# Two graph layers and their feed-forward stages on one core: a new order in the sort, a joined loop in the shared expert, experts' hidden blocks in halves

## What was changed

In the sort: W0 comes as four loads of 1 MB straight into the memory of its low part, VectorE makes the low parts (four in step 0, four in step 1), the lists' clearing comes behind these loads, and VectorE waits for dst alone at the start. The ranks are spread (0,4), (4,11), (11,20). The first products wait for each piece's low part and not for all. Four blocks of `to_row` are made by one instruction, ScalarE copies both halves of z, the columns' second half comes before the quantised block's copy, the ring has six buffers, and 26 columns are left for the last step. Summing, quantising and scores come one step later, and there is one step less. The four lists have buffers of their own.

In the shared expert: each step takes the attention sums and statistics of one pair, and each pair has its own root; the second weight is split in step 1.

In the experts: the hidden block is in two PSUM banks and goes in halves, ScalarE scales before gelu, VectorE alternates low parts, shifts and splits, the biases are loaded behind the first weights and waited for only where they are used, and rw1 is read as 8 KB per partition (row p*8+c in partition p), so the transposes take columns c, c+8, c+16 and so on.

```diff
-RING = 4
-RANK_STEPS = ((0, 7), (7, 14), (14, NT))
+RING = 6
+RANK_STEPS = ((0, 4), (4, 11), (11, NT))
-SORT_STEPS = NT + 4
-SHARED_ROOTS = {1: (0, 2), 2: (2, 6), 4: (6, 12), 7: (12, NT)}
-SHARED_STATS = {0: (0, 1, 2), 1: (3, 4, 5), 2: (6, 7, 8), 3: (9, 10, 11), 4: (12, 13, 14), 5: (15, 16, 17), 6: (18, 19)}
+SORT_STEPS = NT + 3
+LAST_PLACED = 26
...
@@ sort, sync
-            for c in range(KD):
-                load_chunk(c)
-                if c == 1:
-                    load_tile(1)
-                    sp.wait_ge(zeros_ready, 1)
-                    for k in range(LISTS):
-                        sp.dma_start(g.lists[k].rearrange("(p t) k -> p (t k)", p=P), zero).then_inc(lists_clear, 16)
+            for k in range(KD // 2):
+                sp.dma_start(w_raw[:, 2 * k:2 * k + 2, :], w0_rows[2 * k:2 * k + 2].rearrange("c p n -> p c n")).then_inc(w_raw_in[k], 16)
+            load_tile(1)
+            sp.wait_ge(zeros_ready, 1)
+            for k in range(LISTS):
+                sp.dma_start(g.lists[k].rearrange("(p t) k -> p (t k)", p=P), zero).then_inc(lists_clear, 16)
...
             for k in range(LISTS):
                 sp.wait_ge(scattered[k], 16 * (SCATTERED // LISTS))
-                if k == 3:
-                    sp.wait_ge(merge_used, 1)
                 sp.dma_start(list_of[k], ...
...
@@ sort, gpsimd
-            for c in range(KD):
-                pool.wait_ge(raw_in[c % 2], 16 * (c // 2 + 1))
-                pool.wait_ge(w_split, c + 1)
-                q.tensor_tensor(w_lo[:, c, :], raw[:, c % 2, :], w_hi[:, c, :].bitcast(F32), ...
...
@@ sort, scalar, in each step
-                for m in quant_in(s):
-                    ... s_.copy(out, src).then_inc(quant_kept, 1)
-                to_columns(columns[len(columns) // 2:])
+                n = tile_of(s, 2)
+                if n is not None:
+                    act.wait_ge(z_ready, 2 * n + 1)
+                    at_least(act, stored[n % 2], n // 2 * 16)
+                    s_.copy(zout[:, n % 2, 0:HALF], z[:, 0, :]).then_inc(z_copied, 1)
+                to_columns(columns[len(columns) // 2:])
+                for m in quant_in(s):
+                    ... s_.copy(out, src).then_inc(quant_kept, 1)
...
@@ sort, vector
+            def low_parts(first, last):
+                for c in range(first, last):
+                    dve.wait_ge(w_high, c // 2 + 1)
+                    dve.wait_ge(w_raw_in[c // 2], 16)
+                    v.tensor_tensor(w_lo[:, c, :], w_raw[:, c, :], w_hi[:, c, :].bitcast(F32), ALU.subtract).then_inc(w_low, 1)
...
-                    for k in range(4):
-                        ins = v.tensor_scalar(to_row[e, j % RING, k, :], iota_r[e, :], at_row[e, j:j + 1], held[k],
-                                              ALU.is_equal, ALU.mult)
+                    v.scalar_tensor_tensor(out=to_row[e, j % RING], in0=iota_r[e].unsqueeze(1).to_broadcast([EP, 4, P]),
+                                           scalar=at_row[e, j:j + 1],
+                                           in1=held[e, j, :].unsqueeze(2).to_broadcast([EP, 4, P]),
+                                           op0=ALU.is_equal, op1=ALU.mult).then_inc(to_row_ready, 1)
...
@@ shared expert, vector
             for s in range(STEPS):
+                ahead, normed, turning, ending = (pair_of(s, lag) for lag in range(4))
+                if ahead is not None:
+                    sums(ahead * GT)
+                if turning is not None:
+                    low(turning, 0)
+                if normed is not None:
+                    shifts(normed)
+                if ending is not None:
+                    add(ending, 0)
+                if turning is not None:
+                    low(turning, 1)
+                if ending is not None:
+                    add(ending, 1)
+                if ahead is not None:
+                    moments(ahead * GT)
+                    sums(ahead * GT + 1)
+                    moments(ahead * GT + 1)
+                if s < 2:
+                    low_part(s)
...
@@ experts, sync
-                             g.rw1.rearrange("e (c p) f -> p (e c) f", p=P)[:, bass.ds(e * KD, KD), :]).then_inc(m.raw1_in, 16)
+                             g.rw1.rearrange("e (p c) f -> p e c f", p=P)[:, bass.ds(e, 1), :, :].rearrange("p e c f -> p (e c) f")).then_inc(m.raw1_in, 16)
...
@@ experts, tensor
-                                             rows[:, k, q, c * P:(c + 1) * P], g.ident[:])
+                                             rows[:, k, q, :].rearrange("p (n c) -> p c n", c=KD)[:, c, :], g.ident[:])
...
-                    at_least(pe, m.act_ready, it.i)
-                    expert_hidden(t, hidden, w1_hi[:, k], w1_lo[:, k], hi, lo).then_inc(m.hidden_ready, 1)
+                    for c in range(EH // P):
+                        at_least(pe, m.act_ready, 2 * (it.i - 1) + c + 1)
+                        cols = slice(c * P, (c + 1) * P)
+                        split_products(t, hidden[:, c, 0:GT * P], lambda n: (w1_hi[:, k, n, cols], w1_lo[:, k, n, cols]),
+                                       lambda n: (hi[:, n, :], lo[:, n, :]), KD).then_inc(m.hidden_ready, 1)
...
@@ experts, vector
-                    whole = act_out[:].rearrange("p (m n) -> p m n", m=2)
-                    st.link(v.tensor_copy(h_hi[:], whole))
-                    split_vector(v, h_lo[:], whole, h_hi[:], m.split_ready)
+                    split_hidden(it.i, 0)
+                    split_hidden(it.i, 1)
...
 def placed_in(s):
-    upto = lambda k: PLACED * k // (SORT_STEPS - FIRST_PLACED)
+    if s == SORT_STEPS - 1:
+        return range(PLACED - LAST_PLACED, PLACED)
+    upto = lambda k: (PLACED - LAST_PLACED) * k // (SORT_STEPS - 1 - FIRST_PLACED)
```

More of the change, by code:

```diff
@@ L394, in _, with root @@
             act.wait_ge(pool_ready, 3)
-            for c in range(KD):
-                act.wait_ge(raw_in[c % 2], 16 * (c // 2 + 1))
-                s_.copy(w_hi[:, c, :], raw[:, c % 2, :]).then_inc(w_split, 1)
+            s_.activation(warm[:], g.eps[:], ACT.Sqrt, bias=g.eps[:, 0:1])
+            def root(n):
+                k = n % 2
+                act.wait_ge(mv_ready, n + 1)
+                s_.activation(std[:, k:k + 1], mv[:, k, 1:2], ACT.Sqrt, bias=g.eps[:, 0:1]).then_inc(std_ready, 1)
+            for k in range(KD // 2):
+                act.wait_ge(w_raw_in[k], 16)
+                s_.copy(w_hi[:, 2 * k:2 * k + 2, :], w_raw[:, 2 * k:2 * k + 2, :]).then_inc(w_high, 1)
+                if k == 1:
+                    root(0)
             def apart(j):
@@ L492, in places @@
                 late = slice(SCATTERED, EC)
+                dve.wait_ge(edges_in, 32)
+                v.tensor_copy(payload[e, :, 2], w_in[e])
+                v.tensor_copy(payload[e, :, 0], src_in[e])
+                dve.wait_ge(in_row_ready, 1)
+                st.done(v.scalar_tensor_tensor(out=payload[e, :, 1], in0=bucket[e], scalar=-float(P),
+                                               in1=payload[e, :, 1], op0=ALU.mult, op1=ALU.add))
                 dve.wait_ge(v_done, st.n)
@@ L1553, in _ @@
             for s in range(STEPS):
-                for n in SHARED_STATS.get(s + 1, ()):
-                    load(n)
+                if pair_of(s + 1, 0):
+                    load(2 * s + 2)
+                    load(2 * s + 3)
                 i = pair_of(s, 1)
@@ L1760, in _ @@
                     split_vector(v, rw_lo[:], rw[:], rw_hi[:], m.w_low)
+                if turning is not None:
+                    split_hidden(turning, 0)
+                    split_hidden(turning, 1)
             dve.wait_ge(m.logits_turned, 1)
@@ L1998, in _ @@
         def _(sp):
-            with nc.allow_non_contiguous_dma(reason="two thousand parameters"):
-                for c in range(2):
-                    sp.dma_start(all_bias1[:].rearrange("p (e m) -> p m e", m=2)[:, c, :],
-                                 g.rb1.rearrange("e (m p) -> m p e", p=P)[c]).then_inc(m.small_in, 16)
             for i in range(PG):
@@ L2112, in body @@
                                      scale=g.sorted_prob[:, n:n + 1]).then_inc(m.y_scaled, 1)
+                it = item(1)
+                if it:
+                    k = it.i % 2
+                    e = act.value_load(g.expert[0:1, it.i:it.i + 1], min_val=0, max_val=EXPERTS - 1)
+                    if it.i == 0:
+                        act.wait_ge(m.bias1_in, 32)
+                    s.copy(bias1[:, k, :], all_bias1[:, bass.ds(e * 2, 2)]).then_inc(m.bias1_ready, 1)
+                    act.wait_ge(m.bias1_ready, it.i + 1)
+                    for c in range(2):
+                        act.wait_ge(m.hidden_ready, 2 * it.i + c + 1)
+                        at_least(act, m.split_ready, 2 * (it.i - 1) + c + 1)
+                        s.activation(act_out[:, c, :], hidden[:, c, 0:GT * P], ACT.Gelu, bias=bias1[:, k, c:c + 1]).then_inc(m.act_ready, 1)
             in_turn(PG, body, 2)
```

320 lines of the change are left out of this document (159 added, 161 removed).

## The program it belongs to

```python
x = x + gnn0(layernorm(x))          # support = x@W; sum over edges of support[src] * edge_weight at dst
x = x + ffn0(layernorm(x))          # LN, ternary w1 (512x1024), gelu, LN, ternary w2
x = x + attention(layernorm(x))     # 4 heads: z = x@W[h], softmax over each node's edges, weighted sum of z[src]
x = x + moe(layernorm(x))           # shared expert + top 2 of 8 experts
# moe: probs = softmax(x@router_w + router_b); top 2
#   shared = gelu(x@sw1 + sb1) @ sw2 + sb2                 (hidden width 256)
#   expert e = (gelu(x@rw1[e] + rb1[e]) @ rw2[e] + rb2[e]) * prob
```

## Baseline

| | us |
|---|---|
| median of 3 runs | 3326.59 (3323.59 to 3332.73) |
| the profiled execution | 3324.29 |
| its span | 3322.5 |
| PE busy | 2863.1 (86%) |
| DVE busy | 2527.7 (76%) |
| POOL busy | 1646.5 (50%) |
| ACT busy | 1554.2 (47%) |
| DMA | 609.65 MB, mean 183 GB/s |

### Profiler output for the unedited kernel

One profiled execution on the slowest core, in us unless ns is written; L12 is line 12 of the kernel. 1 busy time (PEld: TensorE's weight loads), 2 busy tenths in 40 slices (PEclk: granted clock), 3 DMA queues, 4 the chain that ended last, 5 costly groups with the idle time before them and its releaser, 6 DMA issues. The chain is left out here.

```text
span 3322.5 us, 50656 instructions
## 1 busy us (share of the span) xinstructions
PE 2863.1 (86%) x13830; PEld 2231.5 (67%) x13830; DVE 2527.7 (76%) x5674; ACT 1554.2 (47%) x3033; POOL 1646.5 (50%) x1489
## 2 busy tenths in 40 slices
PE   2988949999997999998998899999998685499996
PEld 1777834444444779777776688888886574478875
DVE  6756859999997673277777899999999765467664
ACT  2544523333334525233333577777775331255553
POOL 2788517666664562577774444444443220033332
PEclk9999979999998995899999899999999797699999
DMA  4433269999992031111111688787777431499996
GB/s 142 123 78 85 75 233 340 351 351 353 348 340 98 1 130 48 21 22 28 21 22 27 211 261 261 260 261 261 260 260 239 144 148 68 165 284 282 280 289 170
DMA packets 218766, 609.65 MB, mean 183 GB/s; under 512 B 42043, under 2 KB 80306, under 8 KB 218494
## 3 DMA queue, kind: packets, MB, share of 16 engines
q0 software_dynamic: 135040, 429.23, 41.1%
q1 hardware_dynamic: 83582, 178.63, 15.7%
HBM read 522.69 MB, written 84.86 MB: 183 GB/s over the span
## 5 line engine op out<-in xcount | busy, mean ns | idle before, releaser
L629 POOL DMA_INDIRECT g_rows<-z_rows,edge_src x704 | 703.5, 999 | 623.3 <-PE g_totals L1403 313.8
L1066 POOL DMA_INDIRECT shared<-el_rows,edge_src x352 | 336.2, 955 | 171.8 <-issue 107.0
L670 ACT ACTIVATE g_scaled_hi<-g_rows,edge_weight_sorted 128x1024 fp32r<-128x1024 f32 x176 | 202.7, 1152 | 370.4 <-DMA g_rows<-z_rows,edge_src 363.9
L684 PE MATMUL g_sums<-g_rows,g_share 128*128 128x512 f32 x704 | 332.5, 595 | 37.7 <-DMA g_rows<-z_rows,edge_src 37.7
L1396 PE MATMUL g_sums<-g_rows,g_share 128*128 128x256 f32 x1408 | 349.8, 392 | 0.0
L1348 ACT ACTIVATE g_scaled_hi<-g_rows,g_factor 128x256 fp32r<-128x256 f32 x704 | 299.9, 496 | 4.2 <-DMA g_rows<-z_rows,edge_src 2.0
L326 POOL DMA_INDIRECT edge_list<-payload,row_i x196 | 245.9, 1254 | 102.6 <-issue 58.2
L1472 DVE SCALAR_TENSOR_TENSOR g_scaled_lo<-g_rows,g_factor,g_scaled_hi 128x256 fp32r<-128x256 f32 x704 | 293.3, 478 | 1.4 <-ACT g_scaled_hi L1348 1.3
L1396 PEld LDWEIGHTS g_sums<-g_rows,g_share 128*128 128x128 f32 x1408 | 256.1, 192 | 28.0
L1251 DVE TENSOR_REDUCE t_largest<-t_masked 128x4 f32<-128x512 f32 x352 | 231.8, 685 | 51.6 <-PE t_masked L1133 45.2
L705 DVE SCALAR_TENSOR_TENSOR g_scaled_lo<-g_rows,edge_weight_sorted,g_scaled_hi 128x1024 fp32r<-128x1024 f32 x176 | 225.8, 1283 | 46.2 <-ACT g_scaled_hi L670 43.4
(11 more groups left out here) (390 smaller groups left out, 7805.9 us busy)
## 6 DMA issues: line engine op xcount, KB each, us to landing
e_raw<-in_L_ffn_rw_dram SPq DMA_DIRECT2D x56, 1024.0 KB, 7.0
g_rows<-z_rows,edge_src POOLq DMA_INDIRECT x704, 5.7
z_rows<-z_zout SPq DMA_DIRECT2D x20, 512.0 KB, 3.5
x_rows<-x_all SPq DMA_DIRECT2D x20, 512.0 KB, 2.6
z_rows<-t_zout SPq DMA_DIRECT2D x20, 512.0 KB, 2.7
s_x<-x_rows SPq DMA_DIRECT2D x20, 512.0 KB, 4.5
xn_rows<-s_rows SPq DMA_DIRECT2D x10, 1024.0 KB, 6.6
z_x<-in_x_dram SPq DMA_DIRECT2D x19, 512.0 KB, 4.0
```

The source lines that it names most:

```text
L629: pool.indirect_dma_start(out=r.rows[:, slot, :], out_offset=None, in_=table, in_offset=bass.IndirectOffsetOnAxis(ap=g.src[:, i * GT + q:i ...
L684: nc.tensor.matmul(sums[:, k, h, :], share[:, k, :], r.rows[:, k * GT, h * HALF:(h + 1) * HALF], start=True, stop=False)
L1066: pool.indirect_dma_start(out=g.edge_el[:, n, :], out_offset=None, in_=g.el, in_offset=bass.IndirectOffsetOnAxis(ap=g.src[:, n:n + 1], axi ...
```

## Expected

Sort bound by TensorE, a third of the shared expert waiting, experts by TensorE or DMA. Sort -55, shared expert -25, experts -32 make -112 from 3326.6, rounded to 3216 us; range 3190 to 3268.

## On the chip

Run time went down by 3.7%.

The changed kernel takes 3201.51 us (median of 8 runs, 3198.57 to 3206.44), the one before 3325.54 in the same runs. The ratio is 0.9625, 95% interval 0.9615 to 0.9636: 124 us less. The forecast was 3216, in a range of 3190 to 3268. The direction and the range held; the point was 14.5 us too high. That it came this near is in part luck: two stages gained 18 us more than forecast and the third 10 us less, so the errors partly cancel.

A forecast was written before the change was run, and what follows sets the result against it.

The forecast's parts named there:

- Sort, start: Sort's start: direct W0 loads and VectorE's low parts bring step 4 about 16 us earlier, first product at 42.5.
- Sort, quantising steps: Eight sort steps with quantisation: columns ahead of the copy and a ring of six cut 20.9 to 16.9 us, 32 us.
- Sort, plain steps: Eleven other sort steps: fewer columns per step save 0.5 us each, 5.5 us in all.
- Sort, group tiles: Sort step with the group tiles: VectorE builds four blocks of a column in one instruction, 3 us saved.
- Sort, end: Sort's end: 26 columns, 28.6 us, hide beside a 35 us load; scatters cost nothing unless slipping over 25 us.
- the fourth list: Sort's end: this list no longer waits for the first merge, 2 us saved, between 0 and 5.
- Shared expert: Shared expert: 15.3 us a step instead of 17.9, 21 us, plus 5 in step 0; 25 us taken.
- Experts, groups: Routed experts: hidden halves remove TensorE's wait, 8 KB packets relieve DMA; groups fall from 14.89 to 13.95 us, 24 us.
- rival B: DMA still bounds experts at 14.6 a group, and the shared stage has a VectorE meeting; 3244 us, chance 0.20.
- rival A: Experts: the strided read doubles a transpose of 8, 2.1 us a group, +48 us, so 3264; chance 0.13.
- Experts, start and end: Routed experts: waiting later for the bias gains 6 us at the start; scaling ahead of gelu gains 4 at the end.
- Clock: Sort: 3.5 us taken back in case TensorE's clock is granted at 1.2 GHz after the 10 us standstill.

The follow-up runs named there:

- x4: Changed kernel with ScalarE copying the turned quantised block ahead of the second half of the columns again, ring of six kept: 3228.85 us.
- x5: Changed kernel with a ring of four instead of six for the placing columns, ScalarE's order as changed: 3203.96 us.
- x11: Changed kernel with rw1 in 1 KB packets, plain transposes, first column placed in step 4 instead of 3, and 34 columns left to the sort's end: 3182.03 us.
- x7: Changed kernel with the whole shared expert's stage as it was before the change: 3234.99 us.
- x1: Changed kernel with rw1 in 1 KB packets again and transposes reading 128 elements side by side, hidden halves kept: 3185.96 us.
- x9: Changed kernel with rw1's 8 KB packets kept but transposes reading side by side, so the experts' result is not the reference's: 3201.67 us.
- x2: Changed kernel with gelu, split and first product waiting for the whole hidden block as before, 8 KB pieces kept: 3227.1 us.
- x3: Changed kernel whose scatter of the experts' results writes rows plainly, leaving out the addition to what is there: 3172.12 us.
- x10: x1 with rw2 also loaded as two loads of 512 KB in 2 KB packets instead of one with 4 KB packets: 3228.8 us.
- x6: Changed kernel with W0's low parts made by GpSimd again instead of VectorE, straight behind ScalarE's high parts, no ring: 3205.91 us.

## Review

### Why the prediction came out as it did

**Sort, start: mechanism right, 4 us too little.** Step 4 was to come 16 us earlier and came 20.4. VectorE had dst at 4.45, not at 7, and its low parts take 1.15 us each; the first product was put at 42.5 and came at 38.6, the first scatter at 67 and came at 64.4. The standstill of some 10 us ahead of the first placement is there with 11.5.

**Sort, quantising steps: right.** 16.9 forecast, 16.4 measured, no wait for `to_col` over 0.2. x4 shows that the order is the cause (20.4 with it undone, 20.9 before); the ring of six, which the forecast named beside it, has no share (x5).

**Sort, plain steps: 0.5 us forecast, 1.1 measured.** "worth 0.75 x 0.69" priced the column that a step loses as one of those that run without a wait. It is the third one of the first half, which always waited for its `to_col`: it took 1.10 us, as those at the end do. Seven whole steps gave 7.8 us and the tail behind the last of them 0.6, where eleven were to give 5.5.

**Sort, group tiles: 3 us forecast, 1.6 measured.** The wait for `to_row` went only from 5.7 to 5.0 us. It comes from the chain that builds the group tiles ahead of it, not from building the blocks.

**Sort, end: cover held, barely.** From the load of x to the first gather it was 46.5 us and is 47.2, so the 2 us of the fourth list don't show either. The columns at the end finish at 398.2, ten before the lists land at 408.3. x11 shows what is next: with x 12.6 us earlier the scatters limit. They "cost nothing unless they slip by over 25 us" was too generous; they end near 390, the gather comes 18.5 us behind that or 47 behind x's load, and so they limit as soon as x starts before 362.

**Shared expert: step right, count of the gain short.** 15.3 us per step forecast, 15.2 measured in seven of nine (15.45 in the mean), no meeting with GpSimd that costs more. But "9 steps x 2.3" has a slip in it, as 17.9 - 15.3 is 2.6, and the nine steps of before were not 17.9 each: the first took 22.3, outside the eight that were averaged (the earlier trace rows begin at step 2). 165.9 us became 139.0, -26.9 and not -21; the start gave 6 for the 5 forecast. x7 confirms the sum.

**Experts, groups: this is the step that failed.** "I take 13.95, nearer to TensorE's sum as part of the packets' time is queueing": it is 14.46, so 10 us were gained and not 24, near the 14.6 of rival B's first half. The term at fault is the price of the 8 KB packets. "1.2 us less per group at best, 0 at worst" had only a gain in it, and they cost 0.2 to 0.7 us (x1 and x11 against x9 and the changed kernel). Their own time did fall: 128 x 316 ns against 1024 x 54 is 0.9 us less of each engine. But the 4 KB packets of rw2 rose from a mean of 189 to 221 ns, 0.5 us more, and the loads took longer to land. That a term of a sum of packet times falls does not say that the sum's stage gets shorter. The argument about queueing itself held: with the same packets as before, x1 has 13.79 us per group and x11 14.16, on both sides of the 13.95, though the packets of before added up to 14.8 us of each engine. TensorE's sum was off as well, without harm to the forecast: not 13.65 but 13.17, since a wait that shows as 1.24 to 1.62 costs 1.8 (15.00 in x2 against 13.17 in x3). The single buffer for each raw weight, by which the landing of a load stands in the chain, is in the prediction for rw1 alone: "its low part now ends near 9.5 us of the group, the load took 6.9, and ScalarE reads it at 15.8". But 9.5 + 6.9 is 16.4, so by its own numbers the load would be late in every group, and it allowed 2 us for that in the whole stage. Then the landing grew to 9.0. How much of the 8 KB packets' cost goes by that way is open.

**Experts, rival A: no.** The strided read does slow a weight load, from 141 to 193 ns, which is the direction of the rule of the Trainium skill that the prediction cites ("Advanced Engine Details and Errata", "SBUF Cachelines"). But a set of 8 transposes, from its first start to that of the next product, takes 0.82 us where it takes 0.79 with plain reads (medians of the changed kernel and x9), so the two sets of a group cost 0.06 us more, and the time of the kernel is the same (x9). The price taken, 0, was right for this kernel, and rival A's, 2.1 us a group, far too high.

**Experts, start and end: near, but not for the causes named.** 6 and 4 us forecast, 5.3 and 6.9 measured (first load of the stage to the fourth of rw2, last load to the end: 60.2 and 57.6 us before, 54.9 and 50.6 now; without the load of the biases that came first, the start gained 3.2). x2 has the later biases and the earlier scaling too and lacks only the halves: 59.1 and 56.3. So what the forecast named gives about 1 us at each place when it stands alone, and the rest comes with the halves.

**Clock.** 3.5 us were taken back for products behind the standstill. The granted clock was 0.84 in the 11 us after it (69 to 80) and 1.00, its upper level of 2.4 GHz, from 81 to 110, so some of it was lost; how much of the 20.4 us it ate wasn't measured by itself.

### What to carry to other kernels

When two resources of a loop are both near full, a wait taken off one of them gives back only a part: 1.8 us off TensorE gave 0.4 per group here, and 0.7 to 1.1 with rw1's old packets (x11, x1). Nor is the other's share a floor: the same packets that filled 0.99 of a group of 14.88 us fitted into one of 13.79 (x1). Look for the transfer whose landing is in the chain, and for its buffers. Cheapest packets are not the fastest transfer: where a weight load shares the DMA engines with gathers and scatters, measure its packet size in the loop. And average a step only over all the steps that the sum is for, the first and the last above all.

### What was not expected of the hardware

- An indirect write that adds takes 327 ns per 4 KB row against 159 for a plain one, in the trace's records of packets; leaving the addition out of 256 rows per group turned a stage that waits for DMA into one in which TensorE is busy 338.8 of 339 us.
- Weight loads in 8 KB packets made a mixed stage slower (290 GB/s) than the same bytes in 1 KB packets (304), though a single 8 KB packet is the cheaper by the byte (medians of 309 ns against 8 x 46). The Trainium skill, "DMA: Bandwidth & Descriptors", section "Queues, rings and completion order", has each engine take turns between queues packet by packet, a packet being several descriptors. If the packets of these records are such turns, which no run shows, larger ones of one queue would hold up the other. That would fit x1 against x9, and it does not fit x10, where 2 KB packets were the worst of all. The cause stays open.
- VectorE's instructions of 20 columns go from 0.18 to 2.3 us beside a two-operand subtraction on GpSimd (x6).
